# A recurrence with its small weight second and attention with its maxima over 64 rows, on one core

### What does this kernel compute?

```python
def step(carry, xs):                         # recurrence, 4 heads of 32, hidden 64
    W0, W1, W2 = carry
    gq = silu(einsum('bhd,bcd->bhc', W0, qi)); hq = einsum('bhd,bcd->bhc', W2, qi)
    o = einsum('boh,bhc->bco', W1, gq * hq)
    gba, hbm = W0 @ ki, W2 @ ki;  sg = silu(gba);  dhid = W1.T @ vi
    dw1 = einsum('bco,bhc,bc->boh', vi, sg * hbm, l1)
    dw0 = einsum('bhc,bcd,bc->bhd', dgba, ki, l0)
    dw2 = einsum('bhc,bcd,bc->bhd', dhid * sg, ki, l2)
    dw = newton_schulz5(dw)                  # 5 x: A = X X'; B = bA + cAA; X = aX + BX
    W = renorm(W + dw, n)                    # each of W0, W1, W2
    return (W0, W1, W2), o

# attention
w = softmax(einsum('bihd,bkhd->bhik', q, k) / sqrt(64), axis=-1)
a = einsum('bhij,bjhd->bihd', w, v)
return a.reshape(b, s, 1024) @ Wo + bo
```

### What does the change do?

In the recurrence the three weights are handled in the order 0, 2, 1 where they are renormed and multiplied, and in the order 0, 1, 2 in Newton-Schulz. The output is copied out of PSUM by ScalarE, and GpSimd adds the residual; only the statistics stay with VectorE, in the third round. GpSimd scales the rows of the next chunk one part at a time, each behind a round. W1T has two buffers. In attention the mask products go over two tiles of 64 rows in place of four of 32, and are issued per key tile, each behind its own wait for the exponential. GpSimd adds all 1024 columns. The sum over partitions comes one round earlier, the output one later, and the normalising is cut in four.

```diff
-NS_ORDER = (0, 2, 1)
+NS_ORDER = (0, 1, 2)
+PRODUCT_ORDER = (0, 2, 1)
+def output_at(ps):
+    return ps[:, B_OUT, CHUNK:2 * CHUNK]
...
+    def keep_output(c):
+        act.wait_ge(S["output"], c + 1)
+        if c > 1:
+            act.wait_ge(S["residual"], c - 1)
+        act.activation(t.o[:, c % 2, :], output_at(ps), ACT.Copy).then_inc(S["output_kept"], 1)
...
-    def residual(c):
-        v.wait_ge(S["output"], c + 1)
-        v.tensor_tensor(k.y_all[:, TPC * c:TPC * c + TPC, :], ps[:, B_OUT, 256:512].rearrange("p (a b) -> p a b", a=TPC),
-                        k.x_all[:, TPC * c:TPC * c + TPC, :], ALU.add).then_inc(S["residual"], 1)
+    def stats(c):
         v.wait_ge(S["residual"], c + 1)
         for i in range(TPC * c, TPC * c + TPC):
             dve.did(v.bn_stats(k.stats[:, i, :], k.y_all[:, i, :]))
...
-        for m in range(2):
-            v.wait_ge(S["last_GX"], 3 * c + m + 1)
+        for n, m in enumerate(PRODUCT_ORDER):
+            v.wait_ge(S["last_GX"], 3 * c + n + 1)
...
+    def residual(c):
+        g.wait_ge(S["output_kept"], c + 1)
+        at = slice(TPC * c, TPC * c + TPC)
+        g.tensor_tensor(k.y_all[:, at, :], t.o[:, c % 2, :].rearrange("p (a b) -> p a b", a=TPC), k.x_all[:, at, :], ALU.add).then_inc(S["residual"], 1)
...
         scale(c + 1)
-        if c < NC - 2:
-            rates(c + 1)
-        if c:
-            blocks(c)
-    gate(NC - 2)
+        for it in range(NI - 1):
+            g.wait_ge(S["G"], 15 * c + 3 * it + 3)
+            if it < 3 and c < NC - 2:
+                rate(c + 1, it)
+            if it == 1 and c:
+                residual(c - 1)
+            if it == 3 and c:
+                blocks(c)
...
-POOL = 832
...
-    if d == 1 and U > 1:
+    if d == 1 and U:
+        return "sum", U - 1
+    if d == 2 and U > 1:
         return "out", U - 2
-    if d == 2 and U:
-        return "sum", U - 1
...
-        if R:
-            pe.wait_ge(S["probs"], 2 * R)
-        for g in range(4):
-            rows = slice(32 * g, 32 * (g + 1))
-            pe.matmul(ps[:, 2 * (g % 2) + g // 2, :], b.ones[rows, :], b.Mr[rows, :], start=True, stop=False, tile_position=(32 * g, 0))
         for i in range(2):
             kc, slot = 2 * d + i, 2 * i
             at = slice(kc * P, (kc + 1) * P)
+            if R:
+                pe.wait_ge(S["probs"], 2 * R - 1 + i)
+            for h in range(2):
+                pe.matmul(ps[:, slot + h, :], b.ones[HEAD[h], :], b.Mr[HEAD[h], :], start=True, stop=False)
...
-    def add(step):                       # VectorE's
-        v.tensor_tensor(b.acc[:, u, at], before, b.Pb[:, step % BUFS, at], ALU.add).then_inc(S["added_dve"], 1)
...
-        u, at = U % 2, slice(0, POOL)    # GpSimd's
-        g.tensor_tensor(b.acc[:, u, at], before, b.Pb[:, step % BUFS, at], ALU.add).then_inc(S["added_pool"], 1)
+        g.tensor_tensor(b.acc[:, u, :], before, b.Pb[:, step % BUFS, :], ALU.add).then_inc(S["added"], 1)
```

More of the change, by code:

```diff
@@ L161, in allocate_ttt @@
     t.WB = sb("WB", [P, HEADS, HID])
-    t.W1T = sb("W1T", [P, 2, P])
+    t.W1T = sb("W1T", [P, 2, 2, P])
     t.N0 = sb("N0", [P, 2 * HID + 1])
@@ L192, in allocate_ttt @@
     t.heads = sb("heads", [P, 2, P])
+    t.o = sb("o", [P, 2, CHUNK])
     t.warm = sb("warm", [P, 4])
@@ L315, in products @@
                 pe.wait_ge(S["weighed"], c + 2)
-        for m in range(3):
+        for n, m in enumerate(PRODUCT_ORDER):
             if c:
-                pe.wait_ge(S["moved"], 3 * (c - 1) + m + 1)
-            elif m == 1:
+                pe.wait_ge(S["moved"], 3 * (c - 1) + n + 1)
+                if n == 1:
+                    pe.wait_ge(S["norms"], 3 * c + 2)
+            elif n == 1:
                 pe.wait_ge(S["v_out"], 2)
@@ L345, in forward_output @@
         if c:
-            pe.wait_ge(S["residual"], c)
+            pe.wait_ge(S["output_kept"], c)
         for i in range(TPC):
             for g in range(2):
-                last = pe.matmul(ps[:, B_OUT, 256 + i * P:256 + (i + 1) * P], t.hq[:, g, i * P:(i + 1) * P], t.W1T[:, g, :], start=(g == 0), stop=(g == 1))
+                last = pe.matmul(output_at(ps)[:, i * P:(i + 1) * P], t.hq[:, g, i * P:(i + 1) * P], t.W1T[:, c % 2, g, :], start=(g == 0), stop=(g == 1))
         last.then_inc(S["output"], 1)
@@ L397, in ttt_pe @@
         u = c % 2
-        parts = ((0, t.k0s[:, u], t.dg), (2, t.v1s[:, u], t.hd), (1, t.k2s[:, u], t.dh))
+        parts = ((0, t.k0s[:, u], t.dg), (1, t.k2s[:, u], t.dh), (2, t.v1s[:, u], t.hd))
         products(c)
@@ L403, in ttt_pe @@
             forward_output(c - 1)
-        pe.wait_ge(S["scaled"], c + 1)
+        pe.wait_ge(S["scaled"], 3 * c + 3)
         for n, (m, feature, rows) in enumerate(parts):
@@ L441, in ttt_pe @@
                 pe.wait_ge(S["X"], 7 * c + 3 + it)
-                if c and it == 0:
-                    pe.wait_ge(S["residual"], c)
                 for n, m in enumerate(NS_ORDER):
@@ L455, in ttt_pe @@
                 pe.wait_ge(S["X"], 7 * c + 7)
-                for m in range(3):
-                    pe.wait_ge(S["G"], at + (1 if m == 0 else 3))
+                for n, m in enumerate(PRODUCT_ORDER):
+                    pe.wait_ge(S["G"], at + (1 if n == 0 else 3))
                     for h in range(HEADS):
@@ L462, in ttt_pe @@
         row_sums(c, 1)
-    forward_output(NC - 2)
     pe.wait_ge(S["features"], NC)
@@ L467, in ttt_pe @@
     turn_w1(NC - 1)
+    forward_output(NC - 2)
     forward_output(NC - 1)
@@ L478, in weigh @@
             act.wait_ge(S["head_squares"], c)
-            act.wait_ge(S["scaled"], c)
+            act.wait_ge(S["scaled"], 3 * c)
         act.activation(t.sq[:, :, :].rearrange("p a b -> p (a b)"), ps[:, bank, :], ACT.Square).then_inc(S["qk_squares"], 1)
@@ L506, in keep_w1 @@
         act.wait_ge(S["w1_turned"], c + 1)
-        if c:
-            act.wait_ge(S["output"], c)
-        act.activation(t.W1T[:, :, :].rearrange("p a b -> p (a b)"), ps[:, W1T_BANK, 256:512], ACT.Copy).then_inc(S["w1_kept"], 1)
+        if c > 1:
+            act.wait_ge(S["output"], c - 1)
+        act.activation(t.W1T[:, c % 2, :, :].rearrange("p a b -> p (a b)"), ps[:, W1T_BANK, 256:512], ACT.Copy).then_inc(S["w1_kept"], 1)
+    def keep_output(c):
+        act.wait_ge(S["output"], c + 1)
+        if c > 1:
+            act.wait_ge(S["residual"], c - 1)
+        act.activation(t.o[:, c % 2, :], output_at(ps), ACT.Copy).then_inc(S["output_kept"], 1)
     act.wait_ge(S["w_turned"], 1)
@@ L528, in ttt_act @@
     for c in range(NC - 1):
+        act.wait_ge(S["products"], 3 * c + 1)
+        act.activation(t.sig[:, :, :], products_at(ps, 0), ACT.Sigmoid).then_inc(S["products_out"], 1)
         if c:
             gate(c - 1)
-        act.wait_ge(S["products"], 3 * c + 1)
-        act.activation(t.sig[:, :, :], products_at(ps, 0), ACT.Sigmoid).then_inc(S["products_out"], 1)
         act.wait_ge(S["products"], 3 * c + 3)
+        act.activation(t.db[:, :, :], products_at(ps, 2), ACT.Copy).then_inc(S["products_out"], 1)
         act.activation(t.hb[:, :, :], products_at(ps, 1), ACT.Copy).then_inc(S["products_out"], 1)
-        act.activation(t.db[:, :, :], products_at(ps, 2), ACT.Copy).then_inc(S["products_out"], 1)
         if c == 0:
@@ L538, in ttt_act @@
         act.activation(t.warm[:, c % 2:c % 2 + 1], k.eps[:, 0:1], ACT.Sqrt)
+        roots(c + 1)
         act.wait_ge(S["q_products"], c + 1)
@@ L541, in ttt_act @@
         act.activation(t.uq[:, c % 2], q_products_at(ps, 1), ACT.Copy).then_inc(S["q_out"], 1)
-        roots(c + 1)
         for n, m in enumerate(NS_ORDER):
@@ L546, in ttt_act @@
             act.activation(t.XT[:, m, :, :], grad_turned_at(ps, m).rearrange("p (a b) -> p a b", a=2), ACT.Copy).then_inc(S["XT"], 1)
+        if c:
+            keep_output(c - 1)
         act.wait_ge(S["grad_sums"], c + 1)
@@ L564, in ttt_act @@
         keep_w1(c)
-        for m in range(2):
-            act.wait_ge(S["w_sums"], 2 * c + m + 2)
-            act.activation(t.NR[:, m * HID:(m + 1) * HID], w_sums_at(ps, m), ACT.Sqrt).then_inc(S["norms"], 1)
+        act.wait_ge(S["w_sums"], 2 * c + 2)
+        act.activation(t.NR[:, 0:HID], w_sums_at(ps, 0), ACT.Sqrt).then_inc(S["norms"], 1)
         act.wait_ge(S["w_rows"], c + 2)
         act.activation(t.NR[:, 2 * HID:2 * HID + 1], t.rs[:, :], ACT.Sqrt).then_inc(S["norms"], 1)
+        act.wait_ge(S["w_sums"], 2 * c + 3)
+        act.activation(t.NR[:, HID:2 * HID], w_sums_at(ps, 1), ACT.Sqrt).then_inc(S["norms"], 1)
         act.activation(t.warm[:, 2 + c % 2:3 + c % 2], k.eps[:, 0:1], ACT.Sigmoid)
@@ L575, in ttt_act @@
     keep_w1(NC - 1)
+    keep_output(NC - 2)
+    keep_output(NC - 1)
 def ttt_dve(k):
@@ L584, in weigh @@
             v.wait_ge(S["turned"], c)
-            v.wait_ge(S["scaled"], c)
+            v.wait_ge(S["scaled"], 3 * c)
         v.tensor_tensor(t.qw[:, :, :], ps[:, qkv_bank(c), :].rearrange("p (a x) -> p a x", a=TPC),
@@ L682, in ttt_dve @@
         head_squares(c + 1)
-        if c:
```

(144 more changed lines are left out.)

### What does the profiler show before the change?

How to read it: one execution, slowest core, us unless ns; L and a number is a source line. 1 busy time by engine, 2 the same in 40 slices (tenths; PEclk the granted TensorE clock), 3 DMA queues, 4 the chain that set the end, 5 groups by cost and what they waited for, 6 DMA issues and landing times.

```text
span 1942.4 us, 35745 instructions
## 1 busy us (share of the span) xinstructions
PE 1715.7 (88%) x13785; PEld 935.6 (48%) x13785; DVE 1404.4 (72%) x2509; ACT 774.3 (40%) x1175; POOL 1094.9 (56%) x644
## 2 busy tenths in 40 slices
PE   5877852848999999999999999999999999996793
PEld 4766641834444444444444444444444444443473
DVE  3576546567787777877777877777788788877575
ACT  2454430423444444444444444434344444442221
POOL 2232202233777777776777777767677777775303
PEclk9978755869999999999999999999999999998797
DMA  7000000210000000000000000000000000002212
GB/s 234 3 3 4 3 1 17 62 29 1 1 1 1 1 1 1 1 1 1 1 1 1 1 1 1 1 1 1 1 1 1 1 1 1 1 1 65 64 41 61
DMA packets 35199, 29.77 MB, mean 15 GB/s; under 512 B 4060, under 2 KB 30928, under 8 KB 35032
## 3 DMA queue, kind: packets, MB, share of 16 engines
q1 hardware_dynamic: 27064, 20.28, 3.6%
q0 software_dynamic: 2048, 4.20, 0.7%
q10 hardware_dynamic: 5920, 3.01, 0.5%
HBM read 18.31 MB, written 9.18 MB: 14 GB/s over the span
## 4 chain that ended last, share of the span: by engine, by line
PE 81%; DVE 9%; issue 5%; POOL 4%; DMA 1%; ACT 1%; SPq 0%; DVEq 0%; POOLq 0%; ACTq 0%
PE psum L1774 23%; PE psum L1759 20%; PE psum L1733 8%; PE psum L1753 6%; PE psum L1789 2%; PE psum L1783 2%; PE psum L1404 2%; PE psum L1706 1%; DVE a_mx L1937 1%; PE psum L1365 1%; PE psum L1180 1%; PE psum L1192 1%; POOL a_acc L2068 1%; PE psum L447 1%; PE psum L452 1%
## 5 line engine op out<-in xcount | busy, mean ns | idle before, releaser
L2068 POOL TENSOR_TENSOR a_acc<-a_acc,a_Pb 128x832 f32<-128x832 f32 x448 | 892.7, 1993 | 311.2 <-ACT a_Pb L1876 277.3
L1937 DVE TENSOR_REDUCE a_mx<-psum 128x2 f32<-128x1024 f32 x512 | 625.7, 1225 | 237.3 <-PE psum L1733 234.3
L1876 ACT ACTIVATE a_Pb<-psum 128x1024 f32<-128x1024 f32 x512 | 496.8, 1022 | 704.4 <-PE psum L1759 701.4
L1774 PE MATMUL psum<-a_Pb,a_Vb 128*64 128x512 f32 x2048 | 494.1, 603 | 0.0
L1988 DVE TENSOR_TENSOR a_acc<-a_acc,a_Pb 128x192 f32<-128x192 f32 x448 | 232.6, 519 | 28.2 <-ACT a_Pb L1876 5.0
L1774 PEld LDWEIGHTS psum<-a_Pb,a_Vb 128*64 128x64 f32 x2048 | 127.0, 136 | 244.5 <-issue 173.6
L1733 PE MATMUL psum<-a_Kh,a_Qh 64*128 64x512 f32 x1024 | 230.9, 447 | 10.6 <-DVE a_mx L1937 10.5
L1759 PE MATMUL psum<-a_Qh,a_Kh 64*128 64x512 f32 x1024 | 231.0, 446 | 0.0
L1733 PEld LDWEIGHTS psum<-a_Kh,a_Qh 64*128 64x128 f32 x1024 | 97.0, 184 | 225.4 <-issue 214.5
L1759 PE MATMUL psum<-a_Ql,a_Kh 64*128 64x512 f32 x1024 | 203.8, 393 | 0.0
L1759 PE MATMUL psum<-a_Qh,a_Kl 64*128 64x512 f32 x1024 | 203.0, 391 | 0.0
(11 more groups left out here) (375 smaller groups left out, 1950.8 us busy)
## 6 DMA issues: line engine op xcount, KB each, us to landing
x_rows<-zero ACTq DMA_DIRECT2D x2, 1472.0 KB, 16.4
g_w<-in_L_ffn_w_eDF_dram SPq DMA_DIRECT2D x2, 1408.0 KB, 9.6
r_W<-in_L_ffn_W_dram SPq DMA_DIRECT2D x1, 2048.0 KB, 11.4
r_tile_x<-x_rows SPq DMA_DIRECT2D x23, 64.0 KB, 1.9
y_rows<-r_tile_y SPq DMA_DIRECT2D x23, 64.0 KB, 1.5
g_tile_x<-x_rows SPq DMA_DIRECT2D x23, 64.0 KB, 1.9
y_rows<-g_tile_y SPq DMA_DIRECT2D x23, 64.0 KB, 1.5
g_w<-in_L_ffn_w_eFD_dram SPq DMA_DIRECT2D x2, 512.0 KB, 11.3
```

The costliest lines, as they stand in the source:

```text
L1774: last = pe.matmul(ps[HEAD[h], B_O, :], b.Vb[:, p // 2 % 2, kc, at], b.Pb[:, step % BUFS, h * QT:(h + 1) * QT], start=(kc == 0), stop=(kc ...
L1876: act.activation(b.Pb[:, step % BUFS, :], ps[:, slot:slot + 2, :].rearrange("p a b -> p (a b)"), ACT.Exp, scale=SCALE).then_inc(S["probs"], 1)
L1937: v.tensor_reduce(b.mx[:, :, qc, quarter:quarter + 1], ps[:, bank:bank + 2, :], AX.X, ALU.max).then_inc(S[f"free{bank}"], 1)
L2068: g.tensor_tensor(b.acc[:, u, at], before, b.Pb[:, step % BUFS, at], ALU.add).then_inc(S["added_pool"], 1)
```

### What were the times without the change?

| | |
|---|---|
| median of 3 runs | 1939.38 us (1936.26 to 1939.78) |
| the profiled execution, its time | 1943.69 us |
| its span | 1942.4 us |
| TensorE busy | 1715.7 us (88%) |
| VectorE busy | 1404.4 us (72%) |
| GpSimd busy | 1094.9 us (56%) |
| ScalarE busy | 774.3 us (40%) |
| chain that ended last | PE 81%, DVE 9%, issue 5%, POOL 4% |

### What was expected?

TensorE was taken to set the pace in attention, some two thirds of the run. Masks 58 us less, GpSimd's end 8 back, recurrence 8 less: about 58 us less, so 1881 us, 8 times in 10 between 1856 and 1918.

### Did it help?

Run time went down by 1.2%.

The changed kernel takes 1915.58 us (1913.27 to 1917.79, 4 runs) against 1939.18 us of the kernel before (4 runs): ratio 0.9884, 95% interval 0.9866 to 0.9902, clear of noise. That is 23.6 us less, where 58 were forecast. The profiled execution took 1917.79 us, its span is 1916.5 us.

A forecast was written before the change was run, and what follows sets the result against it.

The forecast's parts named there:

- The step that failed: In attention: VectorE loses its adds, done in its own slack, so little follows directly; no time was put on it.
- The masks: Attention's mask products: without row-tile changes between 64 and 32, 0.18 to 0.28 us less a round, 46 to 72 us.
- GpSimd at full width: Attention's adds of 1024 columns on GpSimd: 2.50 us each, just fits; about 8 us taken back in the last units.
- The recurrence: Residual sum (0.44 us) leaves VectorE's path and small weight no longer last: 1 to 2 us a chunk, some 8 us.
- The other side: Attention's full-width GpSimd adds take 2.8 us each, 480 need 1344 us and hold the probabilities' buffers: about 1955 us; slower 0.07.

### Why was the prediction wrong in size?

- **Main cause.** The forecast had 58 us, the kernel gained 23.6: the mask products over 64 rows saved 45.7 us and the recurrence 14.2, the longer end took back 7.3 and waits of VectorE for GpSimd 27.9 (differences between runs, summed up below). The largest part of what was missing is a cost that the forecast put at nothing: VectorE's products with two inputs in SBUF wait until GpSimd's running add ends. GpSimd now adds nearly all the time (349 of 400 us in mid attention), and the normalising of the heads, cut into four products of 128 columns on VectorE, meets an add in 123 of 128 cases. Such a product then takes 1.54 us in the place of 0.29 and ends 0.15 us after the add. Attention runs in 32 units of 8 rounds; in two rounds of each unit the reduction of the maxima behind it comes late, and TensorE waits. With the heads copied by an instruction of one input, and the division left out, the kernel took 1887.7 us in the place of 1915.6: the waits cost 27.9 us. The Trainium skill, "SBUF — State Buffer", section Who interferes with whom, states that a VectorE instruction with two SBUF inputs contends with a GpSimd instruction that reads SBUF, and that the order of issue decides who blocks; this trace agrees, with ends 0.15 us after the add's.
- **The step that failed** is "VectorE loses its adds, which it did in its own slack, so little follows directly", together with the price of the wider adds on GpSimd, which counted only whether GpSimd keeps up. What the wider adds do to VectorE's remaining two-input instructions had no term in the sum.
- **That same step was wrong the other way too.** In these kernels VectorE's own adds were not harmless. With them back in the changed kernel it took 1941.2 us, 25.6 more. With only the 64-row masks put into the kernel before, it went from 1940.3 to 1954.9 us: seven of the eight rounds of a unit were 0.15 to 0.22 us shorter, but in the last, VectorE's add, which had begun 0.17 us ahead of GpSimd's and taken 0.36 us, now began 0.03 to 0.04 us behind it in nearly all of the middle units and took 2.1, and the round went from 4.99 to 6.44. In both kernels with 64-row masks and split adds the masks' gain was lost. With the 32-row masks it is the other way round: the changed recurrence with the old attention (adds split, one product) took 1926.1 us, and with the adds, the job order and the cut normalising of the change 1946.7.
- **The masks,** the products that put minus the maximum under the scores in each of 256 rounds, were forecast at 0.18 to 0.28 us a round, 46 to 72 us, and about the middle, 58, went into the sum. The mechanism, time lost when the row tile changes between 64 and 32, held: the steps of 0.43 and 0.33 us became 0.34 and 0.23. The size was the lower bound, the one with 0.1 us kept behind the 128-row products, so this term was 12 us too large. Put back to 32 rows where no product waits, the kernel took 45.7 us more (1933.4 against 1887.7), 0.178 us a round.
- **GpSimd at full width** was forecast to fit (2.50 us an add with its gap, and so it is: starts 2.52 us apart) and to take back about 8 us at the end. It does so once, behind the last unit: the sum waits for four late adds, and the time from the start of attention's last value product to the end of its last output sum is 19.6 us in the place of 12.8, 6.8 us more.
- **The recurrence** was forecast at 8 us. Attention's first value product comes 7.7 us earlier in the trace; alone, the changed recurrence took 1926.1 against 1940.3 us, 14.2 less. The 6 us beyond the forecast are luck as far as is known: nothing in attention was changed in that run, and their cause stays open. Its reason was named only in part: the last step of the small weight takes 1.27 to 1.32 us beside GpSimd's gate product before, and 0.25 us in the middle of the order, an estimate of 7 us over seven chunks. That is the same kind of wait as in attention, and it stood in the trace of before. The sum with the residual, 0.44 us a chunk on VectorE, left at the same time, and no run takes the two apart.
- **The sum, closed by runs:** 1940.3; recurrence alone 1926.1 (-14.2); then full-width adds with the new order, heads copied, masks of 32 rows 1933.4 (+7.3, as much as the longer tail); masks of 64 rows 1887.7 (-45.7); the product of two tiles in the place of the copy 1915.6 (+27.9). Against the forecast's terms: the masks 12 us short, the waits 28 us not foreseen, the recurrence 6 us more than forecast, the cost at the end about as forecast.
- **The other side,** adds of 2.8 us with their gaps and a kernel at 1955 us, did not come: an add takes 2.38 us, 2.52 with its gap.

### What carries over to other kernels?

Before work is moved to GpSimd, list VectorE's instructions with two inputs in SBUF, and look at where they end: one that always ends just after a GpSimd instruction (0.15 and 0.21 us here) was most likely waiting, though the profile counts it as busy. Price it at up to a whole GpSimd instruction (2.1 us beside one of 1.96 here) and look at who stands behind it in VectorE's queue. A wait with nobody urgent behind it costs nothing: in the kernel before, two of VectorE's fifteen adds in a unit took about 1 us in the place of 0.36 in nearly every unit, and yet a unit took 41.47 us there, no more than the 41.52 us of the kernel with 32-row masks in whose rounds no VectorE instruction waited like this. A saving on the engine that sets the pace shifts all phases, so the same collision can be harmless at one spacing and cost 1.5 us at another; measure such savings together with the change that takes the collision away.

### What did the runs show that was not expected?

- Two tenths of a microsecond decided 1.45 us of a round, by turning round which of two adds began first: the masks alone, a pure saving on TensorE, made the kernel before slower (ratio 1.0078, 1.0047 to 1.0108).
- In the changed kernel, splitting work over two engines was worse than giving all of it to the slower one: 1941.2 us with VectorE taking 192 of 1024 columns, 1915.6 with none.
- Not every wait in an instruction is one for a second tensor: a tensor_scalar on 64 columns, one tile and one scalar per row, took 1.28 us beside GpSimd and 0.25 without. The Trainium skill, "SBUF — State Buffer", section Who interferes with whom, counts tensor_scalar among the operations that can enter a mode with two ports and contend with GpSimd; the row agrees. Reciprocals (942 ns) and reductions from PSUM (1.22 us) kept their times in all eight traces, whatever the load of GpSimd.
- Left open: how the unexplained 6 us of the recurrence run split between fewer chance collisions in the loop and the spread of single runs (1913.7 to 1929.0).
